# Three edits and their idle matmuls in an eight-stage decoder kernel: order of the last adapters, opening of the wide attention, fillers in openings

**Profiler page.** How to read it: one execution, slowest core, us unless ns; L and a number is a source line. 1 busy time by engine, 2 the same in 40 slices (tenths; PEclk the granted TensorE clock), 3 DMA queues, 4 the chain that set the end, 5 groups by cost and what they waited for, 6 DMA issues and landing times.

```text
span 340.4 us, 6236 instructions; the slowest of 8 cores (337.3 to 340.4 us)
## 1 busy us (share of the span) xinstructions
PE 313.7 (92%) x2296; PEld 187.0 (55%) x2305; DVE 210.4 (62%) x584; ACT 171.0 (50%) x352; POOL 82.5 (24%) x144
## 2 busy tenths in 40 slices
PE   6989999999899998999998899999899988999785
PEld 2344444337434446989964455656689933444363
DVE  3889944863578834745445568786422259996453
ACT  2467753651568865423345744443444336676260
POOL 5500120083310200300010675760480030000000
PEclk9999999999989999999999999999999999999999
DMA  7689994017890055000077000000700000000000
GB/s 174 129 172 312 346 277 129 1 33 168 215 304 12 2 106 113 0 1 2 0 244 252 0 2 0 2 2 0 225 3 0 3 0 2 0 2 1 2 0 15
DMA packets 10689, 27.67 MB, mean 81 GB/s; under 512 B 1627, under 2 KB 5284, under 8 KB 10276
## 3 DMA queue, kind: packets, MB, share of 16 engines
q1 hardware_dynamic: 10228, 26.44, 28.4%
q10 hardware_dynamic: 432, 0.85, 1.0%
HBM read 25.79 MB, written 1.44 MB: 80 GB/s over the span
## 4 chain that ended last, share of the span: by engine, by line
PE 65%; DVE 14%; issue 8%; ACT 4%; POOL 3%; POOLq 0%; DVEq 0%; ACTq 0%
PE ps L928 12%; PE ps L943 9%; PE ps L484 5%; PE ps L503 5%; PE ps L1299 4%; PE ps L456 3%; PE ps L1316 3%; PE ps L470 3%; DVE junk L697 2%; PE ps L114 2%; PE ps L431 2%; PE ps L1294 1%; PE ps L421 1%; PE ps L1353 1%; POOL norm_st L181 1%
## 5 line engine op out<-in xcount | busy, mean ns | idle before, releaser
L697 DVE CUSTOM_DVE_ANT_0 junk<-ps,masks 128x512 bf16<-128x512 f32 x64 | 41.3, 686 | 7.2 <-PE ps L456 6.9
L928 PE MATMUL ps<-xn,weights_a 128*128 128x256 f32 x192 | 44.5, 381 | 0.8 <-ACT xn L205 0.5
L652 ACT ACTIVATE pbuf<-ps 128x512 f32<-128x512 f32 x64 | 35.9, 595 | 7.3 <-PE ps L484 6.8
L928 PEld LDWEIGHTS ps<-xn,weights_a 128*128 128x128 f32 x192 | 35.2, 190 | 5.3 <-ACT xn L205 0.7
L484 PE MATMUL ps<-qs,ks 98*128 98x256 bf16 (+1 forms) x192 | 30.3, 273 | 1.2 <-issue 0.6
L114 PE MATMUL ps<-identb 128*128 128x512 bf16 x98 | 27.3, 405 | 2.5 <-DVE ps L2031 2.5
L1458 DVE TENSOR_REDUCE mx<-ps 128x1 f32<-128x512 f32 x32 | 20.5, 684 | 14.1 <-PE ps L1267 14.1
L1412 ACT ACTIVATE pbuf<-ps 128x512 f32<-128x512 f32 x32 | 17.4, 595 | 23.2 <-PE ps L1299 23.2
L503 PE MATMUL ps<-pbuf,vs 128*9 128x256 f32 x384 | 27.9, 381 | 0.6 <-ACT pbuf L652 0.3
L962 ACT ACTIVATE pbuf<-ps,cols 128x256 f32<-128x256 f32 x32 | 15.1, 473 | 25.4 <-PE ps L928 24.2
L652 ACT ACTIVATE pbuf<-sc 128x512 f32<-128x512 f32 x32 | 20.0, 630 | 11.1 <-DVE sc L707 11.1
(11 more groups left out here) (256 smaller groups left out, 564.3 us busy)
## 6 DMA issues: line engine op xcount, KB each, us to landing
weights_a<-in_ffn_w SPq DMA_DIRECT2D x8, 512.0 KB, 10.3
weights_a<-in_ffn_w SPq DMA_DIRECT2D x2, 2048.0 KB, 12.9
ks<-k_slots SPq DMA_DIRECT2D x6, 384.0 KB, 7.5
wide<-in_wide_w SPq DMA_DIRECT2D x1, 2048.0 KB, 19.7
weights_b<-in_ffn_w SPq DMA_DIRECT2D x4, 512.0 KB, 23.1
weights_a<-in_ffn_w1a SPq DMA_DIRECT2D x4, 512.0 KB, 9.6
weights_a<-in_ffn_w1b SPq DMA_DIRECT2D x4, 512.0 KB, 11.0
k_slots<-kparts SPq DMA_DIRECT2D x9, 128.0 KB, 2.8
```

The source lines that it names most:

```text
L652: act.activation(c.pT[g % 2][:, n % GROUP, 2 * hf:2 * hf + 2, :], scores, ACT.Exp).then_inc(s["exped"].sem, 1)
L697: dve.tensor_tensor_reduce(c.junk[:, k, :], c.ps[2 * (u % 2) + k][:, :], other[q], 1.0, -3.4e38, ALU.add, ALU.max, c.mx[:, q, n:n + 1]).th ...
L928: ins = pe.matmul(c.ps[i % 4][:, g * S:g * S + S], w[:, e, f * P:f * P + P], c.xnT[:, :], start=True, stop=True)
```

**Starting point.**

| | us |
|---|---|
| median of 3 timed runs | 341.15 |
| lowest to highest | 340.56 to 341.35 |
| the profiled execution's own time | 342.38 |
| span of its slowest cores, 2 and 6 | 340.4, 340.4 |
| spans of cores 0, 1, 3, 4, 5, 7 | 337.3, 338.8, 338.4, 337.8, 337.9, 338.3 |

**Computes.**

```python
# every stage: x = x + block(_layernorm(x)); _layernorm has no gain or bias
def L2_xattn(x, context, ln_gamma, ln_beta, w_q, w_kv, w_out, b_out, gate):   # 16 heads of 64
    xn = _layernorm(x, ln_gamma, ln_beta)
    q = (xn @ w_q).reshape(B, 256, 16, 64)
    k, v = jnp.split(context @ w_kv, 2, axis=-1)
    attn = jax.nn.softmax(jnp.einsum('bqhd,bkhd->bhqk', q * SCALE, k), axis=-1)
    out = jnp.einsum('bhqk,bkhd->bqhd', attn, v).reshape(B, 256, 1024)
    return (out @ w_out + b_out) * jnp.tanh(gate[0])

def L3_ffn(x, W_base, b_base, W_enc, b_enc, W_dec, b_dec, W_down, b_down, W_up, b_up, connected_idx):
    # x viewed as (B, T, 128); N = 8 adapters, H = 32, R = 64
    base = x @ W_base + b_base
    h = relu(einsum('btd,ndh->nbth', x, W_enc) + b_enc)
    recon = einsum('nbth,nhd->nbtd', h, W_dec) + b_dec
    losses = mean((recon - x[None]) ** 2, axis=(2, 3))
    top1 = argmin(losses, axis=0)
    adp = connected_idx[top1]
    mid = relu(einsum('btd,bdr->btr', x, W_down[adp]) + b_down[adp])
    return base + einsum('btr,brd->btd', mid, W_up[adp]) + b_up[adp]
```

**Change tried.** In the last feed-forward the eight decoder products come ahead of the four down products; each difference and each square has a buffer of its own, where two were used in turn; all four middle activations are ACT's (DVE had two), behind the squares; the loss product comes between the two pairs of down products. In the third attention the first block of queries goes to two banks, one for each head pair, with copies and signals of its own for each; the first leading scores come ahead of the second block's projection; the shift rows of a pair are copied in one instruction over 66 partitions instead of two over 2; the norm before it handles its two row blocks apart, each behind its last sum. Idle matmuls: 11 at the kernel's start on a zeroed tile, which wait for one memset (before: 8, behind the identity's making), two in each of the two waits for query parts in the second and fourth attention, and fewer before the first shifts (2 for 3) and before the adapter's choice (3 for 6). The counts of semaphores follow.

```diff
--- before.py
+++ after.py
...
@@ -175,8 +177,28 @@
...
+    def vector_apart(self, dve, last_sum):
+
+        c, s, st = self.core, self.s, self.st
+        chain = Chain(dve, s["ch"])
+        for t in range(QC):
+            last_sum(dve, t)
+            dve.wait_ge(*self.before[t])
+            chain(dve.bn_stats(self.stats[:, t, 0:6], c.xs[:, t, :]))
+            chain(dve.bn_aggr(self.stats[:, t, 8:10], self.stats[:, t, 0:6]))
+            dve.tensor_scalar(st[:, 0, t:t + 1], self.stats[:, t, 9:10], self.grow, self.eps, ALU.mult, ALU.add).then_inc(s["go"].sem, 1)
+        for t in range(QC):
+            dve.wait_ge(*s["pw"].at(t + 1))
+            dve.tensor_scalar(c.xn[:, t, :], c.xs[:, t, :], self.stats[:, t, 8:9], st[:, 1, t:t + 1], ALU.subtract, ALU.mult
+                              ).then_inc(s["normed"].sem, 1)
+
     def gpsimd(self, pool):
         c, s, st = self.core, self.s, self.st
+        if self.apart:
+            for t in range(QC):
+                pool.wait_ge(*s["go"].at(t + 1))
+                pool.tensor_tensor(st[:, 1, t:t + 1], st[:, 0, t:t + 1], c.half[:, t:t + 1], ALU.pow).then_inc(s["pw"].sem, 1)
+            return
         pool.wait_ge(*s["go"].at(1))
         pool.tensor_tensor(st[:, 1, :], st[:, 0, :], c.half[:, :], ALU.pow).then_inc(s["pw"].sem, 1)
 
@@ -417,6 +439,9 @@
             for n in range(PARTS):
                 if b == 0 and k == 0:
 
+                    if not self.masked and n > 0:
+                        pe.wait_ge(*s["q_p0"].at(2))
+                        keep_warm(c, pe, c.ps[6], 2)
                     pe.wait_ge(*(s["q_p0"].at(1), s["ch"].at(2), s["q_split"].at(1))[n])
                 pe.matmul(c.ps[7][PART_ROWS * n:PART_ROWS * n + PART_ROWS, k * S:k * S + S], c.pick[:, head_at(2 * b + k), :],
                           c.qparts[:, n, :], start=True, stop=True, skip_group_check=True)
...
@@ -1233,18 +1265,32 @@
             pe.wait_ge(*c.wide_in.at(16))
         for k in range(2):
             p = 2 * b + k
-            ins = pe.matmul(self.q_banks[b][:, k * S:k * S + S], c.wq[:, p * P:p * P + P], c.xnT[:, :], start=True, stop=True)
-        ins.then_inc(s["q_mm"].sem, 1)
+            ins = pe.matmul(self.first_bank(k) if b == 0 else self.q_banks[b][:, k * S:k * S + S], c.wq[:, p * P:p * P + P], c.xnT[:, :], start=True, stop=True)
+            if b == 0 or k == 1:
+                ins.then_inc(s["q_mm"].sem, 1)
+
+    def first_bank(self, k):
+
+        return self.core.ps[(5, 2)[k]][:, 0:S]
 
     def leading_queries(self, act, b):
 
         c, s = self.core, self.s
-        act.wait_ge(*s["q_mm"].at(b + 1))
+        if b == 0:
+            for k in range(2):
+                act.wait_ge(*s["q_mm"].at(k + 1))
+                act.activation(c.q16[:, k, :], self.first_bank(k), ACT.Copy, scale=DW ** -0.5).then_inc(s["q16"].sem, 1)
+            return
...
     def queries(self, act, b):
         s = self.s
+        if b == 0:
+            for k in (1, 0):
+                act.activation(self.qs2[:, k, :], self.first_bank(k), ACT.Copy, scale=DW ** -0.5).then_inc(s["q_full"].sem, 1)
+            return
...
@@ -1356,16 +1407,16 @@
 
     def tensor(self, pe):
         c, s = self.core, self.s
-        self.project(pe, 1)
         pe.wait_ge(*self.kv.s["k16"].at(HP))
         self.leading(pe, 0)
+        self.project(pe, 1)
         self.leading(pe, 1)
         self.project(pe, 2)
         self.project(pe, 3)
         self.leading(pe, 2)
         pe.wait_ge(*s["zeroed"].at(3))
-        pe.wait_ge(*s["q_full"].at(1))
-        keep_warm(c, pe, c.ps[5], 3)
+        pe.wait_ge(*s["q_full"].at(2))
+        keep_warm(c, pe, c.ps[5], 2)
         self.shifts(pe, 0)
...
@@ -1398,9 +1449,7 @@
 
         def shift_rows(u):
             act.wait_ge(*s["m_tr"].at(u + 1))
-            for k in range(2):
-                r = slice(DW * k, DW * k + 2)
-                act.activation(self.rows[r, u % 2, :], c.ps[5][r, 0:S], ACT.Copy).then_inc(s["m_cp"].sem, 1)
+            act.activation(self.rows[0:DW + 2, u % 2, :], c.ps[5][0:DW + 2, 0:S], ACT.Copy).then_inc(s["m_cp"].sem, 1)
...
@@ -1517,10 +1566,11 @@
...
         block = [core.pbuf[:, k * S:k * S + S] for k in range(10)]
-        self.henc, self.diff, self.sqr, self.mid = block[0:2], block[2:4], block[4:6], block[6:10]
+        self.henc, self.mid = block[0:2], block[6:10]
+        self.diff, self.sqr = ([core.pbuf[:, at + k * S:at + k * S + S] for k in range(AD)] for at in (4096, 6144))
...
@@ -1544,26 +1594,24 @@
         pe.wait_ge(*c.adapt_in)
         for k in range(2):
             pe.matmul(c.ps[k][:, 0:S], c.wenc[:, k * P:k * P + P], c.xnT[:, :], start=True, stop=True).then_inc(s["enc"].sem, 1)
-        for k in range(4):
-            ins = pe.matmul(self.down_bank(k), c.wdown[:, k * P:k * P + P], c.xnT[:, :], start=True, stop=True)
-            if k % 2 == 1:
-                ins.then_inc(s["down"].sem, 1)
         for n in range(AD):
...
             pe.wait_ge(*s["enc_cp"].at(1 if n < 3 else 2))
             wait(pe, s["diff"], n - 3)
             pe.matmul(self.dec_bank(n), c.wdec[:, n, :], self.henc[n // 4][:, :], start=True, stop=True).then_inc(s["dec"].sem, 1)
+        self.tensor_down(pe, (0, 1))
         for q in range(QC):
+            if q == 1:
+                pe.wait_ge(*s["sq"].at(AD))
+
+                pe.matmul(c.ps[1][:, 0:AD], c.ones[:, :], self.part[:, :], start=True, stop=True).then_inc(s["loss_mm"].sem, 1)
+                self.tensor_down(pe, (2, 3))
             pe.matmul(c.ps[6 + q][:, 0:D], c.xnT[:, q * P:q * P + P], c.wbase[:, :], start=True, stop=False)
-        pe.wait_ge(*s["sq"].at(AD))
-
-        pe.matmul(c.ps[1][:, 0:AD], c.ones[:, :], self.part[:, :], start=True, stop=True).then_inc(s["loss_mm"].sem, 1)
-        keep_warm(c, pe, c.ps[2], 6)
+        keep_warm(c, pe, c.ps[2], 3)
         pe.wait_ge(*s["chosen"].at(1))
         pe.transpose(c.ps[0][0:AD + 1, 0:P], self.ad[:, :], c.ident[:, :]).then_inc(s["adT"].sem, 1)
-        pe.wait_ge(*s["mid"].at(2))
-        pe.wait_ge(*s["mid_act"].at(2))
         for k in range(4):
+            pe.wait_ge(*s["mid_act"].at(k + 1))
             pe.wait_ge(*s["up_masked"].at(k + 1))
             for q in range(QC):
                 pe.matmul(c.ps[6 + q][:, 0:D], self.mid[k][:, q * P:q * P + P], self.up[:, k, :], start=False, stop=False)
@@ -1571,6 +1619,12 @@
         for q in range(QC):
             pe.matmul(c.ps[6 + q][:, 0:D], self.adT[:, :], c.obias[:, :], start=False, stop=True).then_inc(s["out"].sem, 1)
 
+    def tensor_down(self, pe, blocks):
+
+        c, s = self.core, self.s
+        for k in blocks:
+            pe.matmul(self.down_bank(k), c.wdown[:, k * P:k * P + P], c.xnT[:, :], start=True, stop=True).then_inc(s["down"].sem, 1)
...
@@ -1578,13 +1632,12 @@
             act.activation(self.henc[k][:, :], c.ps[k][:, 0:S], ACT.Relu, bias=c.cols[:, COLS["benc"] + k:COLS["benc"] + k + 1]
                            ).then_inc(s["enc_cp"].sem, 1)
 
-        act.wait_ge(*s["down"].at(1))
-        for k in (0, 1):
-            act.activation(self.mid[k][:, :], self.down_bank(k), ACT.Relu, bias=self.down_bias(k)).then_inc(s["mid_act"].sem, 1)
         for n in range(AD):
             act.wait_ge(*s["diff"].at(n + 1))
-            wait(act, s["sq"], n - 1)
-            act.activation(self.sqr[n % 2][:, :], self.diff[n % 2][:, :], ACT.Square, accum_out=self.part[:, n:n + 1]).then_inc(s["sq"].sem, 1)
+            act.activation(self.sqr[n][:, :], self.diff[n][:, :], ACT.Square, accum_out=self.part[:, n:n + 1]).then_inc(s["sq"].sem, 1)
+        for k in range(4):
+            act.wait_ge(*s["down"].at(k // 2 * 2 + 2))
+            act.activation(self.mid[k][:, :], self.down_bank(k), ACT.Relu, bias=self.down_bias(k)).then_inc(s["mid_act"].sem, 1)
         act.wait_ge(*s["adT"].at(1))
...
@@ -1605,13 +1658,9 @@
         c, s, chain = self.core, self.s, self.chain
         dve.wait_ge(*self.norm.s["xT_cp"].at(QC))
 
-        dve.wait_ge(*s["down"].at(2))
-        for k in (2, 3):
-            dve.tensor_scalar(self.mid[k][:, :], self.down_bank(k), self.down_bias(k), 0.0, ALU.add, ALU.max).then_inc(s["mid"].sem, 1)
         for n in range(AD):
             dve.wait_ge(*s["dec"].at(n + 1))
-            wait(dve, s["sq"], n - 1)
-            dve.scalar_tensor_tensor(out=self.diff[n % 2][:, :], in0=self.dec_bank(n), scalar=c.cols[:, COLS["bdec"] + n:COLS["bdec"] + n + 1],
+            dve.scalar_tensor_tensor(out=self.diff[n][:, :], in0=self.dec_bank(n), scalar=c.cols[:, COLS["bdec"] + n:COLS["bdec"] + n + 1],
                                      in1=c.xnT[:, :], op0=ALU.add, op1=ALU.subtract).then_inc(s["diff"].sem, 1)
...
@@ -1932,9 +1982,11 @@
 
             @block.tensor
             def _(pe):
+                pe.wait_ge(*m["zero"].at(1))
+                for _ in range(11):
+                    pe.matmul(c.ps[0][:, :], c.junk[:, 0, 0:P], c.junk[:, 0, :], start=True, stop=True)
                 pe.wait_ge(*c.made.at(4))
```

(62 more changed lines are left out.)

**Estimate beforehand.** The prediction took the kernel to be bound, where the change acts, by a chain through several engines. Gains of 2.3 + 0.5 + 0.9 + 0.4 = 4.1 us took 341.15 to about 337.1 us, range 335.0 to 339.3.

**Outcome.** New time over old: 0.9889, so faster.

| | before | after |
|---|---|---|
| median of the timed executions (us) | 341.10 | 337.26 |
| ratio, with its 95% interval | | 0.9889, 0.9866 to 0.9912 |
| spans of the eight cores in the profiled execution (us) | 337.3 to 340.4 | 333.9 to 335.7 |

The kernel is faster by 3.8 us. The page after, parts 2 and 4, on its slowest core, number 3: the clock is at 2.4 GHz everywhere but in one slice, the 35th, which lies in the fourth attention.

A forecast was written before the change was run, and what follows sets the result against it.

The forecast's parts named there:

- The first term: Last feed-forward: decoders first, eight buffers, and half the down products and activations hidden behind the adapter's choice; gain 2.3 us.
- the second: Third attention: one copy of shift rows saves about 0.38 us once, perhaps once more; earlier pairs and halved norm nothing; 0.5 us.
- the third: Idle matmuls: 0.9 us from keeping the slowest core's clock at 94 to 97 us, 0.4 us from the kernel's start.
- each of them yields nothing: Third attention: earlier pairs move no end as PE bounds the opening; halved norm gains nothing, POOL's memsets and powers in series.
- once more as a maybe: Third attention: the shift-row copy's saving of about 0.38 us counts once in the opening and perhaps once more later.
- The 0.4 us for the start: Kernel's start: an earlier clock rise would gain up to 1 us, at even odds, so counted as 0.4 us.
- The strongest way to the other side: Another stage's opening: a PE gap drops the clock to 1.2 GHz, costing 3 to 5 us; time 342 us; slower given 0.03.

**Why the prediction was right, and where its terms were off.**

The change made the kernel faster by 3.8 us, from 341.1 to 337.3 us (ratio 0.9889, 0.9866 to 0.9912; measured again 0.9891). The forecast was 337.1 us, as a sum of 2.3 us from the last feed-forward, 0.5 from the third attention and 1.3 from idle matmuls that keep the clock. The total held, but in part by luck. The first term was right to 0.2 us, the second was half of what it should be, and the third was most likely two to three times too large, so that the errors cancelled.

**Main cause: the last feed-forward, 2.5 us.** It was said that the decoders, whose results give the losses that choose the adapter, stand behind products that nobody needs yet, and that DVE, which forms eight differences, pauses for a buffer that ACT has still to square. Both were on the only path to the choice of the adapter. With this part alone the kernel had a ratio of 0.9947, and from the last norm's power to the end a core took 16.4 us for 18.9. With the new order but two buffers it took 17.25 us: 0.85 us are the buffers', and 1.65 are the order's together with the two middle activations that went from DVE to ACT. The forecast did not name these. In the profiles the first decoder starts 1.43 us sooner and the first difference 1.69 us, so the activations account for some 0.26 us by this reading; no run has one without the other. The down products took 1.74 us of PE, and less than that came off because the decoders now wait for ACT's copy of the encoders' results (their weight loads 0.53 us). The differences run as one block:

```profile
323.41 3.44 DVE L1663 SCALAR_TENSOR_TENSOR pbuf<-ps,cols,xn 128x256 f32<-128x256 f32 x8 [2.82 <-PE ps L1601]
```

The half of the down products and the activations that were moved behind the loss product cost nothing, as was said: from the loss product to the store of the output it is 6.05 us before and after (338.24 - 332.19 and 333.49 - 327.44).

**Third attention: 1.0 us, where 0.5 was said.** With one copy of the shift rows as the only edit, the stretch from the norm ahead of this stage to the next norm shrank by 0.96 us on all eight cores; the whole change, with the opening by pairs and the halved norm, shrank this attention and the stage ahead of it by 0.98 us together. So the copy is nearly all of it, and the other two yield 0.02 us together. It was said that each of them yields nothing, and the sum came out so, but the steps did not. The halved norm did help: the first projection starts 0.31 us sooner on all eight cores, though POOL's memsets and two powers come in series as was said: the two half powers take 1.07 us together and not twice 0.7, and DVE scales the first half behind the first of them. The opening by pairs takes that back: from the first projection to the first products for the shift rows it is 5.75 us for 5.46. The row maxima that these products need are ready 0.8 us sooner (54.1 us behind the fourth norm's power for 54.9) and that moves nothing, so the opening is bound by PE, as was said. Neither was run without the other, so whether the halved norm alone would shorten the kernel by 0.3 us stays open. The size was missed because the 0.38 us that a pair's copy gets shorter was counted once, and once more as a maybe. The trace of the kernel before shows three waits of PE for the rows, 2.6 us in total; with one copy there are two, of 1.4 us in total, so the saving counts three times and 0.2 us of it is lost again later. Two copies of 2 partitions took 0.77 us and one over 66 partitions took 0.38, with 256 elements in each partition: here the number of partitions did not matter. The Trainium skill, ScalarE: Activation LUTs, "What ACT_TABLE_LOAD costs", states one element per cycle and lane and, for immediate operands, 186 ns and 0.833 ns for each element; for 256 that is an estimate of 399 ns by that page, and the trace agrees with 0.38 us.

**Clock: about 0.4 us and not told from nothing, where 1.3 was said.** The step took one profiled execution, found its slowest core at 1.2 GHz between 94 and 97 us, and priced the idle matmuls in that attention by its loss, at 0.9 us; it put 0.4 us on an earlier rise of the clock at the kernel's start. Three things were wrong with the first.

- The time is that of the slowest of eight cores. Falls strike single cores, other ones in each execution. In the spans of the timed executions the idle matmuls made them rarer, 7 of 40 for 20 of 48, but 4 of 5 executions still had at least one such core (6 of 6 without them), and the mean of the longest span went from 336.2 to 335.5 us only.
- They mend some places and not others. In the profiled executions the longer stretch of the second attention (41.8 for 40.35 us) came in 11 of 40 spans with the old idle matmuls and in 0 of 24 with the new, a slow beginning (over 53 us to the second power) in 6 of 40 and 0 of 24. The longer stretch of the fourth attention (49.5 for 48.26) came in 6 of 40 and still in 3 of 24. There the fall comes some 10 us behind the idle matmuls, which on the slowest core after the change end at 275.4 us, while its clock is at the full level until past 284 us (windows below). That they lie too early to prevent it is argued and not tested.
- They cost a core whose clock never falls 0.2 us in the second attention and 0.1 us in the fourth, which the forecast had as nothing.

The 0.4 us for the start is not refuted: the first product of keys took up to 2.08 us, and 1.9 us or more on 11 of 40 cores, with the old idle matmuls, and never more than 1.47 us on 24 cores with the new ones. The mean stretch to the second power is 51.8 us for 52.1, so 0.3 us on an average core.

Windows of core 3, kernel after the change, in the fourth attention (PE, PEld, DVE, ACT, POOL busy with counts, then the granted clock):

```profile
281.00:284.00 3.00, 2.62 (x23) 1.10 (x21) 2.81 (x10) 1.82 (x3) 0.40 (x2) 1.00 0.03 5
284.00:287.00 3.00, 2.29 (x17) 0.89 (x16) 3.00 (x8) 2.14 (x4) 0.00 (x0) 0.89 0.00 0
287.00:290.00 3.00, 3.00 (x20) 1.22 (x19) 2.56 (x8) 1.43 (x3) 0.40 (x2) 0.54 0.00 0
```

PE was busy 2.29 us of 3 us, and then ran 3 us near the lower level. With the idle matmuls alone put into the kernel before, the ratio was 1.0008 (0.9979 to 1.0037); with them alone taken out of the kernel after, 0.9904 for 0.9891. Neither tells a gain from none, and the first leaves 0.7 us at most.

The strongest way to the other side, a fall of the clock in a gap that the new order opens, did not come: with the new last feed-forward alone its stretch was 16.4 to 16.6 us on all eight cores, and no other stretch was longer than the ones seen before. The 3 to 5 us that such a fall was said to cost are shown by no run; the falls in these profiles cost 1.25 to 1.45 us each.

**What stays open.** The three parts alone multiply to 0.9943, and the whole had 0.989 twice. The intervals of the parts are 0.2 to 0.3% to either side, so the gap of 0.54% lies at the edge of what they allow, and it is not explained further; the sum on an undisturbed core, 2.5 + 1.0 - 0.3 = 3.2 us or 0.9906, lies within the interval of the whole. Why the kernel with the idle matmuls alone took 2.55 us beyond its longest span, where the kernel before took 1.96, was not found, and it may hide a small gain.

**What to carry to other kernels.**

Before a stage's products are ordered, ask which one the longest chain behind them needs first, and put whatever is needed only at the end into the waits of that chain; then count the buffers between two engines that run at nearly the same pace, since two can cost a pause on every second item. Read a gain of one part at its own place in the trace too, since two parts can cancel: here a norm gained 0.3 us and the opening behind it lost them. Copy narrow rows that lie on several partitions in one instruction, and count all the places where another engine waits for the copy. Price a clock loss over all cores of several executions and not by the slowest core of one, because removing it from one place can leave the maximum over the cores almost where it was (here 0.7 us lower).

**What the runs showed of the hardware.**

Two cores of one execution, with the same program and PE busy for the same 2.04 and 2.05 us of 3, parted: one stayed at 2.4 GHz, the other fell to 1.2 GHz and lost 1.4 us. The same matmuls at a kernel's start, behind the same eight idle ones, took 2.05 to 2.08 us on cores 2 and 6 (the first product of keys) and 1.10 to 1.43 us on the six others in one execution, near the ratio of the two levels; the profile's windows print 1.00 for the granted clock in these first microseconds on every core, so the level is read here from the durations alone. The Trainium skill, TensorE: Matmul & The Clock Gate, "What's actually happening", states that the number of slow matmuls at a kernel's start differs from run to run; the traces agree: with this start unchanged the first product took 1.9 us or more on two or three of the eight cores, and in each of five executions on other ones (2 and 6; 0, 1 and 3; 5 and 6; 4 and 5; 1 and 6). Here it thus also differs from core to core.

Away from the clock, a stretch of 33 to 111 us between two norms repeated within 0.04 us on all eight cores of every profiled execution of kernels that had the same instructions in it. A change of 0.1 us in one stage can thus be read from a single profile, while the time of the whole kernel does not show 0.4 us in six executions.
